# Layer 3 attention: one pass of score products with the maximum subtracted in place, three pairs of PSUM banks, operands of 128 rows and columns

## The diff under test

The scores are made once. The transposed maximum is added onto them where they lie, so that the second pass of eight products is gone; each chunk has one pair of banks out of three, and its scores wait for the exponential three chunks back. The subtraction follows one chunk behind the scores instead of two, with the weighing of values ahead of it. The key rows, query rows, the transposed maximum and the 0/1 matrix are filled with zeros up to 128 rows, and the matmuls take 128 key columns instead of 125 (the three extra output rows are not read). GpSimd writes the zeros: those of the key rows during layer 2's feed-forward, the others beside the query projection.

```diff
+KEYS_PADDED = KEYS + 4
...
         @block.gpsimd
         def _(pool):
+            C.pad_keys(pool, 0)
             C.rest_keys(pool, 0, 0, 0)
...
             C.rest_keys(pool, 0, 1, C.PIECES - 1)
+            pool.wait_ge(C.rests[1], C.PIECES)
+            C.pad_keys(pool, 1)
...
-    kx = C.kx = k.sb("k3_rows", [len(PRODUCTS) * ROWS, SETS3, HT, KEYS], BF16, scope=scope)
+    kx = C.kx = k.sb("k3_rows", [128, SETS3, HT, KEYS_PADDED], BF16, scope=scope)
...
+    def pad_keys(eng, n):
+
+        eng.memset(kx[used_rows:, n].rearrange("p t k -> p (t k)").bitcast(F32), 0.0).then_inc(C.padded, 1)
+        eng.wait_ge(C.padded, 2 * n + 1)
+        eng.memset(kx[0:used_rows, n, :, KEYS:], 0.0).then_inc(C.padded, 1)
+        eng.wait_ge(C.padded, 2 * n + 2)
...
-    RING, FOLD_RING, SLOTS_S = 9, 4, 2
-    TURN_LAG, SHIFT_LAG, FOLD_LAG, SUM_LAG, INV_LAG, SCALE_LAG, PV_LAG = 1, 2, 3, 4, 5, 6, 8
+    RING, FOLD_RING, SLOTS_S, SLOTS_P = 9, 4, 2, 3
+    TURN_LAG, SHIFT_LAG, FOLD_LAG, SUM_LAG, INV_LAG, SCALE_LAG, PV_LAG = 1, 1, 3, 4, 5, 6, 8
...
-    qx = k.sb("q3_blocks", [QROWS, B, HT, TP], BF16, scope=scope)
+    qx = k.sb("q3_blocks", [128, B, HT, TP], BF16, scope=scope)
-    minus_T = k.sb("minus_top3_T", [2 * HEADS, SLOTS_S, 2, TURN_COLS], BF16, scope=scope)
-    own_head = k.sb("own_head3", [2 * HEADS, HEADS, S], BF16, scope=scope)
+    minus_T = k.sb("minus_top3_T", [128, SLOTS_S, 2, TURN_COLS], BF16, scope=scope)
+    own_head = k.sb("own_head3", [128, HEADS, S], BF16, scope=scope)
...
-            pool.tensor_tensor(own_head[:], first, second, ALU.add)
+            do = Steps(pool, zeroed)
+            do(pool.tensor_tensor(own_head[0:2 * HEADS], first, second, ALU.add))
+            for z in (own_head, minus_T):
+                do(pool.memset(z[2 * HEADS:4 * HEADS], 0.0))
+                do(pool.memset(z[4 * HEADS:], 0.0))
+            do(pool.memset(qx[QROWS:], 0.0))
...
-            def products(m, t, to, stop):
+            def products(m, t):
                 b, n, c, at = m // PER, m // CHUNKS, chunk(m), t % (HT // 2)
-                return pe.matmul(to[:, t // (HT // 2), at * TP:(at + 1) * TP],
-                                 C.kx[:, n % SETS3, t, c * CH:(c + 1) * CH], qx[:, b, t, :],
-                                 start=(stop or at == 0), stop=stop)
+                return pe.matmul(slot_banks(m)[:, t // (HT // 2), at * TP:(at + 1) * TP],
+                                 C.kx[:, n % SETS3, t, c * CH:c * CH + 128], qx[:, b, t, :],
+                                 start=(at == 0), stop=True, skip_group_check=True)
             def scores(m):
...
-                else:
-                    pe.wait_ge(max_done, m)
+                elif m == 1:
+                    pe.wait_ge(qx_ready, 2 * B)
+                elif m >= SLOTS_P:
+                    pe.wait_ge(exped, m - SLOTS_P + 1)
                 for t in range(HT):
-                    ins = products(m, t, score_banks, True)
+                    ins = products(m, t)
                 ins.then_inc(s_done, 1)
             def turn(m):
-                if m >= SLOTS_S:
-                    pe.wait_ge(exped, m - SLOTS_S + 1)
...
             def subtract(m):
                 pe.wait_ge(top_moved, m + 1)
-                for t in range(HT):
-                    products(m, t, shifted_banks(m), False)
                 for a in range(2):
-                    ins = pe.matmul(heads(shifted_banks(m)[:, a, :]),
-                                    minus_T[:, m % SLOTS_S].rearrange("p a n -> p (a n)")[:, 0:CH],
-                                    own_head[:, a * HEADS // 2:(a + 1) * HEADS // 2, :], start=False, stop=True)
+                    ins = pe.matmul(heads(slot_banks(m)[:, a, :]),
+                                    minus_T[:, m % SLOTS_S].rearrange("p a n -> p (a n)"),
+                                    own_head[:, a * HEADS // 2:(a + 1) * HEADS // 2, :], start=False, stop=True,
+                                    skip_group_check=True)
...
+                if m >= PV_LAG:
+                    weigh(m - PV_LAG)
                 if SHIFT_LAG <= m < TOTAL + SHIFT_LAG:
                     subtract(m - SHIFT_LAG)
-                if m >= PV_LAG:
-                    weigh(m - PV_LAG)
```

More of the change, by code:

```diff
@@ L2333, in lay_keys @@
                 for h in range(2):
-                    sp.dma_start(kx[ROWS * i:ROWS * (i + 1), n % SETS3, h * HT // 2:(h + 1) * HT // 2, :],
+                    sp.dma_start(kx[ROWS * i:ROWS * (i + 1), n % SETS3, h * HT // 2:(h + 1) * HT // 2, 0:KEYS],
                                  parts[64 * h:64 * (h + 1), part, :]).then_inc(C.kx_in[n], 16)
@@ L2346, in move_values @@
                         ALU.add).then_inc(C.v_moved, 1)
+    used_rows = len(PRODUCTS) * ROWS
+    C.padded = k.sem("l3a_padded")
+    def pad_keys(eng, n):
[3 more added lines that the diff above has]
+        eng.wait_ge(C.padded, 2 * n + 2)
+    C.pad_keys, C.rests = pad_keys, rests
     C.load_ctx, C.load_first, C.lay_keys = load_ctx, load_first, lay_keys
@@ L2364, in layer3_attention @@
     PER, TOTAL = SETS3 * CHUNKS, B * SETS3 * CHUNKS
-    RING, FOLD_RING, SLOTS_S = 9, 4, 2
-    TURN_LAG, SHIFT_LAG, FOLD_LAG, SUM_LAG, INV_LAG, SCALE_LAG, PV_LAG = 1, 2, 3, 4, 5, 6, 8
-    S_BANK, SHIFTED_BANK, O_BANK = 0, 2, 7
-    Q_BANK = SHIFTED_BANK
+    RING, FOLD_RING, SLOTS_S, SLOTS_P = 9, 4, 2, 3
+    TURN_LAG, SHIFT_LAG, FOLD_LAG, SUM_LAG, INV_LAG, SCALE_LAG, PV_LAG = 1, 1, 3, 4, 5, 6, 8
+    S_BANK, O_BANK = 0, 7
+    Q_BANK = 2
     TURN_AT, TURN_COLS = HQ // 2, 64
@@ L2382, in layer3_attention @@
     minus = k.sb("minus_top3", [CH, FOLD_RING, 2 * HEADS], BF16, scope=scope)
-    minus_T = k.sb("minus_top3_T", [2 * HEADS, SLOTS_S, 2, TURN_COLS], BF16, scope=scope)
-    own_head = k.sb("own_head3", [2 * HEADS, HEADS, S], BF16, scope=scope)
+    minus_T = k.sb("minus_top3_T", [128, SLOTS_S, 2, TURN_COLS], BF16, scope=scope)
+    own_head = k.sb("own_head3", [128, HEADS, S], BF16, scope=scope)
     ext = k.sb("extract3", [128, 4, S], scope=scope)
     red = k.sb("extract3_sum", [128, S], scope=scope)
-    q_done, q_steps, q_split, q_picked, qx_ready = (
-        sem(n) for n in ("q_done", "q_steps", "q_split", "q_picked", "q_blocks_ready"))
+    zeroed, q_done, q_steps, q_split, q_picked, qx_ready = (
+        sem(n) for n in ("zeroed", "q_done", "q_steps", "q_split", "q_picked", "q_blocks_ready"))
     layer_norm(k, loads=lambda sp: sp.dma_start(C.ffn_pack[:], d["pack_l3f"]).then_inc(C.ffn_in, 16))
@@ L2392, in layer3_attention @@
         :, :, :, u * S:(u + 1) * S]
-    block_of = lambda u, h2: qx[:, u].rearrange("p (a t) n -> p a t n", a=2)[:, :, :, h2 * S:(h2 + 1) * S]
+    block_of = lambda u, h2: qx[0:QROWS, u].rearrange("p (a t) n -> p a t n", a=2)[:, :, :, h2 * S:(h2 + 1) * S]
     with nc.Block() as block:
@@ L2450, in layer3_attention @@
     heads = lambda z: z.rearrange("p (h q) -> p h q", q=S)
-    score_banks = ps[0:CH, S_BANK:S_BANK + 2, 0:HQ // 2]
-    shifted_at = lambda m: SHIFTED_BANK + 2 * (m % SLOTS_S)
-    shifted_banks = lambda m: ps[0:CH, shifted_at(m):shifted_at(m) + 2, 0:HQ // 2]
+    slot = lambda m: S_BANK + 2 * (m % SLOTS_P)
+    slot_banks = lambda m: ps[:, slot(m):slot(m) + 2, 0:HQ // 2]
     chunk = lambda m: m % CHUNKS
@@ L2490, in scores @@
                 if m == 0:
+                    pe.wait_ge(C.padded, 2 * SETS3)
                     pe.wait_ge(qx_ready, 2)
-                else:
-                    pe.wait_ge(max_done, m)
+                elif m == 1:
+                    pe.wait_ge(qx_ready, 2 * B)
+                elif m >= SLOTS_P:
+                    pe.wait_ge(exped, m - SLOTS_P + 1)
                 for t in range(HT):
-                    ins = products(m, t, score_banks, True)
+                    ins = products(m, t)
                 ins.then_inc(s_done, 1)
             def turn(m):
-                if m >= SLOTS_S:
-                    pe.wait_ge(exped, m - SLOTS_S + 1)
-                elif m == 0:
-                    pe.wait_ge(qx_ready, 2 * B)
                 pe.wait_ge(low_ready, m + 1)
                 for a in range(2):
-                    ins = pe.matmul(ps[0:2 * HEADS, shifted_at(m) + a, TURN_AT:TURN_AT + TURN_COLS], minus[:, m % FOLD_RING, :],
-                                    ident16[0:CH, a * TURN_COLS:(a + 1) * TURN_COLS], start=True, stop=True)
+                    ins = pe.matmul(ps[0:2 * HEADS, slot(m) + a, TURN_AT:TURN_AT + TURN_COLS], minus[:, m % FOLD_RING, :],
+                                    ident16[0:CH, a * TURN_COLS:(a + 1) * TURN_COLS], start=False, stop=True,
+                                    skip_group_check=True)
                 ins.then_inc(top_turned, 1)
@@ L2554, in move_turned @@
                 act.wait_ge(top_turned, m + 1)
-                act.activation(minus_T[:, m % SLOTS_S], ps[0:2 * HEADS, shifted_at(m):shifted_at(m) + 2,
+                act.activation(minus_T[0:2 * HEADS, m % SLOTS_S], ps[0:2 * HEADS, slot(m):slot(m) + 2,
```

(4 more changed lines are left out.)

## The program it belongs to

```python
def _L3_xattn_ref(Q, K1, K2, ...):
    Qp = Q @ Wq + bq
    K1p = K1 @ Wk1 + bk1;  K2p = K2 @ Wk2 + bk2
    V1p = K1p @ Wv1 + bv1; V2p = K2p @ Wv2 + bv2
    Q_ = _split_heads(Qp)
    K_ = concatenate([_split_heads(K1p), _split_heads(K2p)], axis=1)
    V_ = concatenate([_split_heads(V1p), _split_heads(V2p)], axis=1)
    scores = einsum('bqd,bkd->bqk', Q_, K_) / sqrt(DIM)
    A = softmax(scores, axis=1)
    out = Q_ + einsum('bqk,bkd->bqd', A, V_)
    ...
```

## The kernel as it stood

| what | before |
|---|---|
| device time, median of 2 runs | 710.72 us (709.54 to 711.89) |
| the profiled execution | 697.16 us, span of its slowest core 695.4 us |
| spans of the 8 cores | 656.7 to 695.4 us |
| TensorE busy | 519.4 us (75%) |
| VectorE busy | 407.2 us (59%) |
| ScalarE busy | 287.8 us (41%) |
| GpSimd busy | 190.0 us (27%) |
| score products (768 matmuls, both passes) | 89.2 us busy, weight loads 77.1 us |
| subtraction matmuls (96) | 39.7 us busy |
| maximum on VectorE (48) | 52.3 us busy, 1,090 ns each |
| exponential on ScalarE (48) | 44.0 us busy, 917 ns each |

### Profiler output for the unedited kernel

The page is one execution under the profiler, slowest core; times in us unless marked ns, Lnnn a source line. Parts: engine busy times, 40 slices in busy tenths (PEclk is TensorE's granted clock), DMA queues, the critical chain, the costliest instruction groups (busy, mean ns, idle before and its releaser), DMA issues. The chain is left out here.

```text
span 695.4 us, 11232 instructions; the slowest of 8 cores (656.7 to 695.4 us)
## 1 busy us (share of the span) xinstructions
PE 519.4 (75%) x4281; PEld 347.8 (50%) x4281; DVE 407.2 (59%) x959; ACT 287.8 (41%) x481; POOL 190.0 (27%) x196
## 2 busy tenths in 40 slices
PE   4888975994227878774139995547999999999962
PEld 1745733752113656563117773335766657665531
DVE  3414744555767878646676764445759845554535
ACT  3452623233234868531118874433435442222321
POOL 0000613220501413003074100122638544333330
PEclk9777976555565999977558997557769955555555
DMA  8200094473000190069930001294764709100000
GB/s 256 62 1 2 2 144 55 63 93 109 0 0 1 49 127 4 1 231 254 159 78 1 20 2 43 108 105 65 102 77 58 78 1 115 19 2 1 0 1 4
DMA packets 13201, 43.35 MB, mean 62 GB/s; under 512 B 2442, under 2 KB 2554, under 8 KB 12924
## 3 DMA queue, kind: packets, MB, share of 16 engines
q1 hardware_dynamic: 13148, 42.64, 34.3%
HBM read 23.56 MB, written 0.06 MB: 34 GB/s over the span
## 5 line engine op out<-in xcount | busy, mean ns | idle before, releaser
L2585 DVE TENSOR_REDUCE top<-ps 125x16 f32<-125x896 f32 x48 | 52.3, 1090 | 72.0 <-PE ps L2482 71.9
L2482 PEld LDWEIGHTS ps<-q_blocks,k_rows 96*125 96x125 bf16 x768 | 77.1, 192 | 32.2 <-issue 22.6
L2482 PE MATMUL ps<-q_blocks,k_rows 96*125 96x112 bf16 x768 | 89.2, 283 | 3.0 <-DMA k_rows<-k_parts 1.8
L2646 POOL TENSOR_TENSOR folded<-probs 125x448 f32<-125x448 f32 x48 | 54.3, 1131 | 101.3 <-ACT probs L2563 99.2
L2563 ACT ACTIVATE probs<-ps 125x896 f32<-125x896 f32 x48 | 44.0, 917 | 64.1 <-PE ps L2519 64.1
L726 POOL TENSOR_TENSOR scores<-scores,inverse 128x448 f32<-128x448 f32 x16 | 16.3, 1018 | 110.2 <-DVE inverse L691 110.2
L2519 PE MATMUL ps<-own_head,minus_top_T 32*125 32x448 bf16 x96 | 39.7, 505 | 0.0
L2532 PE MATMUL ps<-probs,v_scaled 125*32 125x224 f32 x384 | 39.5, 510 | 0.2 <-POOL v_scaled L2656 0.2
L1662 DVE CUSTOM_DVE_ANT_0 l1a_logits<-ps,l1a_mask 112x1000 f32<-112x1000 f32 (+1 forms) x32 | 28.7, 934 | 8.2 <-PE ps L1471 8.0
L345 PE MATMUL ps<-const_pack,scratch 112*128 112x112 f32 x22 | 5.9, 383 | 36.3 <-DVE scratch L313 33.8
L2604 DVE TENSOR_REDUCE sums<-folded 125x16 f32<-125x448 f32 x48 | 29.3, 610 | 5.6 <-POOL folded L2646 5.6
(11 more groups left out here) (398 smaller groups left out, 1183.3 us busy)
## 6 DMA issues: line engine op xcount, KB each, us to landing
k_rows<-parts_region SPq DMA_DIRECT2D x48, 187.5 KB, 21.3
k_rows<-k_parts SPq DMA_DIRECT2D x48, 187.5 KB, 8.5
l2a_fside<-in_fside SPq DMA_DIRECT2D x2, 2625.0 KB, 28.2
experts<-in_experts SPq DMA_DIRECT2D x8, 384.0 KB, 5.9
parts_region<-in_ctxT SPq DMA_DIRECT2D x4, 750.0 KB, 7.4
ctx<-in_ctxT SPq DMA_DIRECT2D x2, 750.0 KB, 9.5
l1a_mask<-in_mask SPq DMA_DIRECT2D x2, 656.2 KB, 16.5
l2a_mask<-in_mask SPq DMA_DIRECT2D x2, 656.2 KB, 12.9
```

What stands on the lines that cost most here:

```text
L2482: return pe.matmul(to[:, t // (HT // 2), at * TP:(at + 1) * TP], C.kx[:, n % SETS3, t, c * CH:(c + 1) * CH], qx[:, b, t, :], start=(stop o ...
L2585: v.tensor_reduce(top[:, m % RING, :].rearrange("p (a h) -> p a h", a=2), score_banks.rearrange("p a (h q) -> p a h q", q=S), X, ALU.max). ...
L2646: pool.tensor_tensor(folded[:, m % FOLD_RING, :].rearrange("p (h q) -> p h q", h=HEADS), z[:, :, 0:S // 2], z[:, :, S // 2:S], ALU.add).th ...
```

## Timing with the edit

Run time went down by 7.0%.

| | before | changed |
|---|---|---|
| device time, median | 695.57 us (689.4 to 711.89, 10 runs) | 649.52 us (641.31 to 659.07, 11 runs) |
| ratio of the two | | 0.930, 95% interval 0.923 to 0.938 |
| stage on each of the 8 cores, lowest, median, highest | 154.9, 181.6, 196.0 us | 137.9, 139.2, 140.5 us |
| clock granted in the stage, lowest and highest core | 0.62, 0.87 | 0.87, 0.93 |
| TensorE waiting for key rows in the stage | 0.4 to 2.7 us | 5.9 to 11.5 us |

A forecast was written before the change was run, and what follows sets the result against it. It took TensorE, mostly at 1.2 GHz, to bound the layer 3 attention, with VectorE next; 710.7 - 50 (stage 192 to 142) + 3 for zero fills gave about 664, 666 us with the slowest core; range 644 to 695.

The forecast's parts named there:

- half of the page's 89.2 us of products, 44.6 us, goes from 192: 147 left: Layer 3 attention: dropping one of two passes of eight products per chunk saves 44.6 us at an unchanged TensorE clock.
- I lean to a slightly better mix than before: 142 us: Layer 3 attention: filled operands may give a slightly better mix of 1.2 and 2.4 GHz, making the stage 142 us.
- TensorE sat at 1.2 GHz though never idle, so being occupied is not enough, and 128 rows may bring the clock up.: Layer 3 attention: filled operands keep more of TensorE's array at work, which may raise its clock from 1.2 GHz.
- I estimate 2.6 to 2.8 us for a chunk: Layer 3 attention at 2.4 GHz: VectorE takes over as bound, with 2.24 us own work per chunk and negations that stretch.
- At the full clock all through, VectorE sets 48 x 2.7 = 130 us: Layer 3 attention, case of 2.4 GHz throughout: VectorE sets the stage at 130 us.
- The zero fills take 6 us or more each, and the second delays the next block by some 3 us.: GpSimd's two fills of 6,016 elements ahead of the stage: the first fits idle time, the second adds some 3 us.
- At 1.2 GHz 3.08 us are left of 4.12 us.: Layer 3 attention at 1.2 GHz: a chunk of 4.12 us loses a pass of 1.04 us, leaving 3.08 us.

## Looking back

### Why the prediction was right in its time, and where its reasons missed

The forecast was 666 us, 45 less than the 710.7 us known then, by a stage of 142 us in place of 192; measured were 649.5 against 695.6 us, 46 less, and a stage of 139.2 us in place of 181.6 (medians of eight cores). The time lies inside the range of 644 to 695.

**The main cause.** The gain comes from TensorE's clock, and the clock from rows filled with zeros. With one pass and nothing filled, the kernel took 673.9 us and its stage 162 us at a clock of 0.59 to 0.68. With both passes kept and everything filled, it took 649.7 us and 140 us at 0.93 to 0.96: the whole gain, without dropping a single product. And with one pass and 128 columns, filling nothing but the subtraction's two matmuls per chunk, from 32 to 128 rows, took the stage from 156.6 us at 0.61 to 0.69 to 141.7 us at 0.86 to 0.90.

**"With the clock as before, half of the page's 89.2 us of products, 44.6 us, goes from 192: 147 left", and "I lean to a slightly better mix than before: 142 us".** This is the step that failed, in both of its terms. The pass dropped alone left a stage of 162.0 us in the median, not 147. On a core with nearly the same clock before and after (0.64 and 0.66), TensorE's busy time did fall by 46.3 us (189.8 to 143.5), but the stage, read from end to end, by only 33.5 us (194.3 to 160.8), as idle time rose from 4.5 to 17.3 us; in the median the stage lost 20 us (181.6 to 162.0), since the clock fell too, from 0.69 to 0.66. The filling, put at 5 us, then took 22.8 us more (162.0 to 139.2). So the pass was put some 15 us too high and the filling some 18 us too low, and that 142 us lies beside 139.2 us is luck. The two do not add up either: next to the filling the dropped pass gave about 1 us (140.0 to 139.2).

**"TensorE sat at 1.2 GHz though never idle, so being occupied is not enough, and 128 rows may bring the clock up."** This held, and more than was said. With the rows filled and 125 columns the clock was 0.87 to 0.93; with the columns filled and the rows not, 0.61 to 0.69. What was missed is which matmuls: the subtraction, which alone brought 0.86 to 0.90, had a quarter of the rows and 39.7 us of TensorE's time, beside products at three quarters.

**"I estimate 2.6 to 2.8 us for a chunk", and "At the full clock all through, VectorE sets 48 x 2.7 = 130 us".** This branch, which the sum did not take, came close to what happened. On the slowest core of the changed kernel the first maximum started at 494.6 us and the last at 625.6 us, 131.0 us for 47 steps or 2.79 us each; less the 11.5 us in which the score products waited for key rows it is about 2.5 us. As the pace of an undisturbed chunk the estimate was too long: in the last key set, without projections, it was 1.95 or 2.20 us, and the second negation took 0.17 or 0.43 us in most chunks there, not the 1.06 us that it had shown at its worst. VectorE as the bound is shown in part only: with its sum cut from 606 to 256 ns its busy time in the stage fell by 10.8 us on one core, but the wait for key rows grew by 6.0 us there, and the median stage fell by 2 us.

**Terms that were left out.** Key rows of the next set: with the chunks faster, the score products wait for them for 5.9 to 11.5 us in three places, where they had waited 0.4 to 2.7 us. And the end of the pipeline: the last weighing started 6.6 us after the last maximum (632.2 and 625.6 us).

**"The zero fills take 6 us or more each, and the second delays the next block by some 3 us."** One took 5.11 us; from the end of the last key remainder to the first product 20.8 to 21.7 us passed instead of 19.4 to 19.6 us, so the delay is 1.3 to 2.3 us. The first fill lay in idle time, as said.

**"At 1.2 GHz 3.08 us are left of 4.12 us."** Measured 2.93 us unfilled, and 2.68 us with 128 columns, whose pass is shorter (0.93 against 1.10 us). The Trainium skill, page "TensorE: Matmul & The Clock Gate", section "Weight-path perf modes — Fast Weight Load (FWL) and DoubleRow", says that the fast weight load is on when a load has 128 weights and the type is not FP32. The trace agrees: at 1.2 GHz a load of 125 bfloat16 columns took up to 231 ns and one of 128 up to 153 ns, both with 96 rows, and the pass of eight became 0.17 us shorter.

### What to carry to other kernels

Where TensorE is busy all the time and its granted clock is 0.50, read the row counts of its matmuls before counting its work: a short operand filled with zeros from 32 to 128 rows made a matmul of this kernel 5 ns longer (347 to 352 ns at 2.4 GHz, 630 to 635 ns at 1.2 GHz), and brought the clock from 1.2 to 2.4 GHz over most of a stage. Try the filling alone and start with the matmul that has the fewest rows, as the subtraction had here; only then ask whether work must be dropped. And when an engine gets faster, look at what is delivered per unit of its old pace, here the key rows of the next set.

### What the runs showed of the hardware that was not expected

- The granted clock went with how many rows the matmuls had, not with whether TensorE was busy. With operands of 32 and 96 rows it was 0.59 to 0.72 over the stage on 23 of 24 cores (the kernel before, one pass unfilled, and columns filled alone), and long stretches ran at 1.2 GHz though TensorE was busy for 10.00 of 10 us; with the subtraction's rows filled, or all rows, it was 0.86 to 0.96 on all 40 cores of five kernels, and at 2.4 GHz in stretches where TensorE was busy only 7.17 of 10 us. The added rows hold zeros. The Trainium skill, page "TensorE: Matmul & The Clock Gate", section "Part 1: The HAM clock gate (the "warmup" mystery)", says that the gate is set "based on how busy the PE has been recently"; if busy is read as never idle, these traces differ from it, and the measurement decides. What the chip counts was not measured.
- Short operands do not always lose the clock, and that is what made the cores differ. Before, stages of the same work took 154.9 to 196.0 us at clocks of 0.87 to 0.62. In the last key set the short matmuls kept seven cores at 1.2 GHz, but core 7 ran the same ones at 2.4 GHz to the end of its stage, with TensorE as busy as on the others (columns: stretch and its length, busy us and count of PE, PEld, DVE, ACT and POOL, clock, DMA share, GB/s):

```profile
600.00:610.00 10.00, 10.00 (x121) 6.19 (x114) 8.83 (x23) 5.17 (x9) 6.02 (x9) 1.00 0.01 2
```

Why this core kept the upper level is not known. In the changed kernel all eight cores took 137.9 to 140.5 us.
- A zero fill of 32 partitions x 6,016 float32 elements took GpSimd 5.11 us, about 0.85 ns per element of a partition, where its subtraction of 500 took 1.13 us.
